# Graph layer with low-rank FFN: the fold of the hidden layer moved from TensorE to VectorE, and the order around it changed

## The edit

The folding product, a float32 matmul that added the two halves of partitions of the hidden layer, goes. `hidden_parts` on ScalarE copies 64 partitions x 256 columns, VectorE adds the other 64 partitions to them and then the two halves of columns, and Gelu reads SBUF and writes PSUM. The neighbours' product stands 9 matmuls into the product and no longer ahead of it, `turn_y` at 22, `ffn_in` at 29, `ffn_out` at 43, `turn_x` at 48 (the end); the first three tiles have cuts of their own (`EARLY`). On VectorE the statistics stand ahead of `mix`, the sums of the hidden layer behind the coefficients, and `result` between the two halves of `add_bias`. On ScalarE `relu` stands ahead of `transposed`, and `high_part` ahead of `hidden_parts`. On GpSimd the low transposed part is that of the tile one step older, and stands right behind the residual. The hunks that only declare a one-element tile `pause` and semaphores are left out.

```diff
--- before.py
+++ after.py
@@ -40,8 +40,9 @@
     YB = 2
     BIG = 1000.0
     ROOT = -256.0 / 3.0
-    LINKS = 9
-    CUTS = (12, 19, 36, 40)
+    LINKS = 8
+    CUTS = (9, 22, 29, 43, 48)
+    EARLY = ((12, 26, 26, 48, 48), (10, 15, 15, 30, 48), (11, 25, 29, 44, 48))
     WIN = 4
     FIRST = [min(max((CN * c + CN // 2 + P // 2) // P - WIN // 2, 0), NT - WIN) for c in range(CH)]
     PIECES = 5
...
@@ -119,12 +120,14 @@
         uv2_a = sb("uv2_a", [P, D], F32R)
         uv2_b = sb("uv2_b", [P, D], F32R)
         b1_t = sb("b1_t", [P, 1], F32)
-        h_sum = sb("h_sum", [P, P], F32)
-        h_t = sb("h_t", [P, P], F32)
+        h_two = sb("h_two", [P, 2 * P], F32)
+        h_lo, h_half = h_two[0:FF, :], h_two[FF:P, :]
+        fold = h_two[:, 0:P]
+        h_all = sb("h_all", [P, P], F32)
+        h_sum = h_all[FF:P, :]
         h_a = sb("h_a", [P, P], F32R)
         h_b = sb("h_b", [P, P], F32R)
         ident = sb("ident", [P, P], F32)
-        fold = sb("fold", [P, P], F32)
         below = sb("below", [P, P], F32)
         ones = sb("ones", [P, 1], F32)
         iota_t = sb("iota_t", [P, 2 * HT], F32)
...
@@ -188,6 +192,7 @@
         ps_z = ctx.enter_context(nc.psum_tensor("ps_z", [P, D], F32))
         ps_t = ctx.enter_context(nc.psum_tensor("ps_t", [P, D], F32))
         ps_q = ctx.enter_context(nc.psum_tensor("ps_q", [P, D], F32))
+        h_t = ps_q[0:FF, H2:H2 + P]
         dinv_dram = nc.dram_tensor("dinv_dram", [P * NT, 1], F32, kind="Internal").ap()
 
 
...
@@ -463,6 +468,9 @@
                     tm, tj = tile(m, j, -1)
                     if exists(tm, tj):
                         residual(tm, tj)
+                    tm, tj = tile(m, j, -2)
+                    if exists(tm, tj):
+                        low_transposed(tm, tj)
                     tm, tj = tile(m, j, 1)
                     if over and exists(tm, tj):
                         general(tm, tj)
...
@@ -473,9 +481,6 @@
                     tm, tj = tile(m, j, 2)
                     if exists(tm, tj):
                         low_rows(tm, tj)
-                    tm, tj = tile(m, j, -1)
-                    if exists(tm, tj):
-                        low_transposed(tm, tj)
 
                 steps(pool, step)
 
...
@@ -571,26 +576,26 @@
 
                 t = number(m, j)
                 act.wait_ge(h_ps, t + 1)
-                wait(act, h_folded, t)
-                act.copy(h_sum[:, :], ps_q[:, 0:P]).then_inc(h_parts, 1)
+                wait(act, h_summed, t)
+                act.copy(h_lo[:, :], ps_q[FF:P, 0:2 * P]).then_inc(h_parts, 1)
 
             def hidden(m, j):
                 t = number(m, j)
-                act.wait_ge(h_folded, t + 1)
-                wait(act, h_ready, t * 2)
-                act.activation(h_t[:, :], ps_q[:, H2:H2 + P], ACT.Gelu_apprx_tanh, bias=b1_t[:, :],
+                act.wait_ge(h_summed, t + 1)
+                wait(act, out_ready, t)
+                act.activation(h_t, h_sum[:, :], ACT.Gelu_apprx_tanh, bias=b1_t[FF:P, :],
                                scale=1.0).then_inc(h_gelu, 1)
 
             def hidden_high(m, j):
                 t = number(m, j)
                 act.wait_ge(h_gelu, t + 1)
                 wait(act, q_ps, t)
-                act.copy(h_a[:, :], h_t[:, :]).then_inc(h_hi, 1)
-                act.copy(h_b[0:FF, :], h_t[0:FF, :]).then_inc(h_ready, 1)
+                act.copy(h_a[0:FF, :], h_t)
+                act.copy(h_b[0:FF, :], h_t).then_inc(h_hi, 1)
 
             def step(m, j):
-                order = [(-2, hidden_parts), (1, high_part), (-2, hidden), (-2, hidden_high), (-1, normalise), (2, high_rows),
-                         (2, own_rows), (-1, transposed), (0, relu)]
+                order = [(1, high_part), (-2, hidden_parts), (-2, hidden), (-2, hidden_high), (-1, normalise), (2, high_rows),
+                         (2, own_rows), (0, relu), (-1, transposed)]
                 if isinstance(m, int) and number(m, j) == -1:
                     order = [(1, high_part), (2, high_rows), (2, own_rows)]
                 for shift, what in order:
...
@@ -764,9 +769,17 @@
                 dve.wait_ge(g_in[j], m * 16 + 16)
                 for h in range(2):
                     ins = dve.bn_stats(ln_st[:, 2, h, :], g_t[:, j, h * H2:(h + 1) * H2])
-                return ins
-
-            def coefs(m, j, measured=False):
+                ins.then_inc(measured, 1)
+
+            def second_statistics(m, j):
+
+                t = number(m, j)
+                dve.wait_ge(x1_ready, t + 1)
+                for h in range(2):
+                    ins = dve.bn_stats(ln_st[:, 0, h, :], x1_t[:, j, h * H2:(h + 1) * H2])
+                ins.then_inc(f_measured, 1)
+
+            def coefs(m, j):
 
 
                 ft, fj = tile(m, j, -1)
...
@@ -776,26 +789,12 @@
                 start = (number(m, j) + 2) * LINKS
                 which = range(0 if ffn else 1, 3 if ahead else 1)
                 cols = slice(which[0], which[-1] + 1)
-                if measured:
-                    link = links(coef_link, start + 1)
-                    dve.wait_ge(coef_link, start + 1)
-                else:
-                    link = links(coef_link, start)
-                    if ahead:
-                        ins = statistics(am, aj)
-                    if exists(*tile(m, j, -2)):
-                        hidden_sum(*tile(m, j, -2))
-                    if ffn:
-                        dve.wait_ge(x1_ready, ft + 1)
-                        for h in range(2):
-                            ins = dve.bn_stats(ln_st[:, 0, h, :], x1_t[:, fj, h * H2:(h + 1) * H2])
+                if ffn:
+                    dve.wait_ge(f_measured, ft + 1)
                 if ahead:
-                    wait(dve, nb_sum, t - B + 1)
-                if not measured:
-                    link(ins)
-                if ahead:
-                    dve.tensor_scalar(spread[:, aj, :], iota_1[:, :], nb_row[:, bass.ds(t, 1)], None,
-                                      ALU.is_equal).then_inc(spread_ready, 1)
+                    dve.wait_ge(measured, t + 1)
+                dve.memset(pause[:, :], 0.0)
+                link = links(coef_link, start)
                 for c in which:
                     ins = dve.bn_aggr(ln_mv[:, c, :], ln_st[:, c, :, :])
                 link(ins)
...
@@ -805,13 +804,18 @@
                     dve.tensor_scalar(f_sc[:, fj, :], ln_y[:, 0:1], 1.0 / ROOT, None, ALU.mult)
                     dve.scalar_tensor_tensor(f_bi[:, fj, :], ln_mv[:, 0, 0:1], -1.0 / ROOT, ln_y[:, 0:1], ALU.mult,
                                              ALU.mult).then_inc(f_coef, 1)
-                if ahead:
-                    dve.wait_ge(d_in[aj], am * 16 + 16)
-                    dve.tensor_scalar(g_sc[:, aj, :], ln_y[:, 2:3], 1.0 / ROOT ** 3, g_dinv[:, aj:aj + 1], ALU.mult,
-                                      ALU.mult).then_inc(g_coef, 1)
-                    dve.tensor_scalar(x_sc[:, aj, :], ln_y[:, 1:2], own_sc[:, bass.ds(t, 1)], None, ALU.mult)
-                    dve.scalar_tensor_tensor(x_bi[:, aj, :], ln_mv[:, 1, 0:1], own_bi[:, bass.ds(t, 1)], ln_y[:, 1:2],
-                                             ALU.mult, ALU.mult).then_inc(x_coef, 1)
+            def row_coefs(m, j):
+
+                t = number(m, j)
+                dve.wait_ge(d_in[j], m * 16 + 16)
+                wait(dve, nb_sum, t - B + 1)
+                dve.tensor_scalar(spread[:, j, :], iota_1[:, :], nb_row[:, bass.ds(t, 1)], None,
+                                  ALU.is_equal).then_inc(spread_ready, 1)
+                dve.tensor_scalar(g_sc[:, j, :], ln_y[:, 2:3], 1.0 / ROOT ** 3, g_dinv[:, j:j + 1], ALU.mult,
+                                  ALU.mult).then_inc(g_coef, 1)
+                dve.tensor_scalar(x_sc[:, j, :], ln_y[:, 1:2], own_sc[:, bass.ds(t, 1)], None, ALU.mult)
+                dve.scalar_tensor_tensor(x_bi[:, j, :], ln_mv[:, 1, 0:1], own_bi[:, bass.ds(t, 1)], ln_y[:, 1:2],
+                                         ALU.mult, ALU.mult).then_inc(x_coef, 1)
 
             def neighbour_rows(m, j):
 
...
@@ -825,24 +829,33 @@
 
                 t = number(m, j)
                 dve.wait_ge(h_parts, t + 1)
-                dve.tensor_tensor(h_sum[:, :], ps_q[:, P:2 * P], h_sum[:, :], ALU.add).then_inc(h_summed, 1)
+                wait(dve, h_gelu, t)
+                dve.tensor_tensor(h_half[:, :], ps_q[0:FF, 0:2 * P], h_lo[:, :], ALU.add).then_inc(h_halves, 1)
+                dve.wait_ge(h_halves, t + 1)
+                dve.tensor_tensor(h_sum[:, :], h_half[:, 0:P], h_half[:, P:2 * P], ALU.add).then_inc(h_summed, 1)
 
             def hidden_low(m, j):
                 t = number(m, j)
                 dve.wait_ge(h_hi, t + 1)
-                dve.tensor_tensor(h_a[FF:P, :], h_t[FF:P, :], h_a[FF:P, :].bitcast(F32),
+                dve.tensor_tensor(h_a[FF:P, :], h_t, h_a[0:FF, :].bitcast(F32),
                                   ALU.subtract).then_inc(h_ready, 1)
 
-            def add_bias(m, j):
```

(112 more changed lines are left out.)

## The program it belongs to

```python
x = x + gnn(layernorm(x), src, dst, W, b)
x = x + ffn(layernorm(x), U1, V1, b1, U2, V2, b2)

def layernorm(x):                       # eps = 1e-5, over the 1024 columns
    return (x - mean(x)) / sqrt(var(x) + eps)

def gnn(x, src, dst, W, b):
    n = x.shape[0]                      # 10000 nodes
    src, dst = concat(src, arange(n)), concat(dst, arange(n))
    deg = segment_sum(ones, dst, n)
    dinv = rsqrt(deg)
    h = x @ W                           # (10000, 1024) @ (1024, 1024), float32
    out = segment_sum(h[src] * (dinv[src] * dinv[dst])[:, None], dst, n) + b
    return relu(out)

def ffn(x, U1, V1, b1, U2, V2, b2):     # 1024 -> 256 -> 64 -> 256 -> 1024
    H = gelu((x @ U1) @ V1 + b1)
    return (H @ U2) @ V2 + b2
```

## The kernel as it stood

| what | value |
|---|---|
| time, median of 3 | 1302.23 us (1302.07 to 1302.30) |
| the profiled execution: own time, span | 1301.74 us, 1300.3 us |
| TensorE busy (PE) | 1250.3 us, 96% |
| VectorE busy (DVE) | 1058.3 us, 81% |
| GpSimd busy (POOL) | 771.7 us, 59% |
| ScalarE busy (ACT) | 704.9 us, 54% |
| granted TensorE clock, mean | 0.984 |
| TensorE's waits for GpSimd's low transposed part (L418) | 7.0 us in 2 waits, longest 4.4 us |
| TensorE's waits for the low part of the hidden layer (L833) | 4.3 us in 2 waits, longest 3.2 us |
| TensorE's waits for the low rows of the neighbours (L411) | 11.0 us in 3 waits, longest 7.5 us |

### Its profile

One profiled execution on the slowest core, in us unless ns is written; L12 is line 12 of the kernel. 1 busy time (PEld: TensorE's weight loads), 2 busy tenths in 40 slices (PEclk: granted clock), 3 DMA queues, 4 the chain that ended last, 5 costly groups with the idle time before them and its releaser, 6 DMA issues. The chain is left out here.

```text
span 1300.3 us, 21605 instructions
## 1 busy us (share of the span) xinstructions
PE 1250.3 (96%) x6530; PEld 1056.4 (81%) x6530; DVE 1058.3 (81%) x2782; ACT 704.9 (54%) x888; POOL 771.7 (59%) x590
## 2 busy tenths in 40 slices
PE   4689999999999999999999999999999999999994
PEld 4478888888888888888888888888888888888883
DVE  8878888888888888888888888888888888888852
ACT  3336555555555555555555555555555555555542
POOL 6556655666666556666665566666655666666432
PEclk9799999999999999999999999999999999999996
DMA  6212222222222222222222222222222222222101
GB/s 234 85 33 90 94 81 78 82 92 83 81 87 95 86 78 80 97 80 81 80 95 89 86 79 94 84 78 81 94 91 83 82 93 88 82 80 92 43 33 37
DMA packets 39959, 109.98 MB, mean 85 GB/s; under 512 B 12428, under 2 KB 13516, under 8 KB 39926
## 3 DMA queue, kind: packets, MB, share of 16 engines
q1 hardware_dynamic: 26022, 89.03, 18.5%
q0 software_dynamic: 13904, 20.55, 5.3%
HBM read 89.48 MB, written 41.00 MB: 100 GB/s over the span
## 5 line engine op out<-in xcount | busy, mean ns | idle before, releaser
L1058 PE MATMUL ps_z<-w_lo,yt_hi 128*128 128x512 f32 x1264 | 508.1, 402 | 0.0
L1058 PE MATMUL ps_z<-w_hi,yt_hi 128*128 128x512 f32 x1264 | 504.5, 399 | 2.5 <-DVE yt_lo L873 2.4
L1058 PE MATMUL ps_z<-w_hi,yt_lo 128*128 128x512 f32 x1264 | 495.6, 392 | 0.0
L411 POOL TENSOR_TENSOR gn_r<-shared,in_tile 128x1024 fp32r<-128x1024 f32 x79 | 189.0, 2392 | 354.5 <-issue 282.2
L1058 PEld LDWEIGHTS ps_z<-w_hi,yt_hi 128*128 128x128 f32 x1264 | 238.1, 188 | 55.4 <-DVE yt_lo L873 2.8
L1058 PEld LDWEIGHTS ps_z<-w_hi,yt_lo 128*128 128x128 f32 x1264 | 238.7, 189 | 47.1
L1058 PEld LDWEIGHTS ps_z<-w_lo,yt_hi 128*128 128x128 f32 x1264 | 239.0, 189 | 40.4
L418 POOL TENSOR_TENSOR xt_r<-shared,xt_r 128x1024 fp32r<-128x1024 f32 x79 | 190.3, 2409 | 112.6 <-ACT shared L568 112.6
L845 DVE TENSOR_TENSOR shared<-ps_z,shared 128x512 f32<-128x512 f32 x158 | 109.2, 691 | 125.7 <-PE ps_z L1058 125.7
L426 POOL TENSOR_TENSOR shared<-shared 128x1024 f32<-128x1024 f32 x79 | 189.3, 2396 | 0.0
L559 ACT ACTIVATE shared<-shared,f_bi,f_sc 128x1024 f32<-128x1024 f32 x79 | 98.3, 1245 | 116.3 <-DVE f_bi L806 116.3
(11 more groups left out here) (178 smaller groups left out, 1777.3 us busy)
## 6 DMA issues: line engine op xcount, KB each, us to landing
shared<-in_x SPq DMA_DIRECT2D x78, 512.0 KB, 3.2
out<-shared SPq DMA_DIRECT2D x78, 512.0 KB, 2.6
shared<-in_L_gnn_W SPq DMA_DIRECT2D x8, 512.0 KB, 3.6
shared<-in_x,idx_src POOLq DMA_INDIRECT x79, 4.3
g_dinv<-dinv_dram,idx_dinv POOLq DMA_INDIRECT x79, 3.1
shared<-in_L_ffn_U SPq DMA_DIRECT2D x1, 1024.0 KB, 7.1
shared<-in_L_ffn_V SPq DMA_DIRECT2D x1, 1024.0 KB, 10.7
shared<-in_L_gnn_b SPq DMA_DIRECT2D x1, 512.0 KB, 5.0
```

The costliest lines, as they stand in the source:

```text
L411: pool.tensor_tensor(gn_r[:, :], gn_t, gn_hi_t.bitcast(F32), ALU.subtract).then_inc(gn_lo, 1)
L1058: mm = pe.matmul(ps_z[:, h * H2:(h + 1) * H2], y_part, w_part, start=(k == 0 and part == 0), stop=last)
```

## Timing with the edit

The edit saved 1.4% of the run time.

The changed kernel takes 1283.30 us (median of 4, 1282.67 to 1283.98) against 1302.19 us (4 runs beside it): 18.9 us less, ratio 0.9855, interval 0.9838 to 0.9872. The span fell from 1300.3 to 1281.1 us, by 19.2 us.

The account below looks back on a forecast made before the run. TensorE, busy throughout at a granted clock of 1.00, bounds the kernel. 1302.2 us less 18 us for the folds gives 1284; the beginning may give back 2 us and the end costs about 1: 1283 us, range 1277 to 1292.

Parts of the forecast that it names:

- The fold's price: On TensorE: two product matmuls with the fold between take 0.69 us, less 0.46, so the fold costs 0.23 us.
- The sum: Over all tiles on TensorE: the folding product leaves, 79 tiles x 0.23 = 18 us less, giving 1284 us.
- The other TensorE blocks only change places: In each tile on TensorE: only the folding product leaves; the reordered blocks starve TensorE nowhere, no stall in the steady state.
- The start: At the beginning: the first tiles' own cuts may give back 2 us.
- The slack: Between the FFN's input and output products: 14 product matmuls, 3.2 us, of which the work between needs about 2.8 us.
- The way to the other side: VectorE reaches the hidden layer's low part 0.3 us per tile late, TensorE waits, 1308 us; chance of slower 0.06.
- The other slacks: In each tile: the second half of the bias has about 0.4 us of slack, GpSimd's parts over 1 us.
- VectorE's load: On VectorE: the old sum of 0.29 us becomes two, about 0.35 us more per tile; it has room.
- The end: At the kernel's end: the residual now stands ahead of the low transposed part, which costs about 1 us.

## Afterwards

### Why the prediction held, and where its terms missed

**The cause.** TensorE is busy without a gap from the third tile to the last, and the fold was a float32 matmul on it. With a matmul of its size put back into the changed kernel, its result unused, the time is 1301.71 us: the whole gain of 18.9 us is gone. With the fold left out of the old kernel and nothing else moved, it is 1281.69 us. So the fold's time on TensorE is the gain. The rearrangement adds nothing to it (1283.30 us with both): by stretches of the traces it gives 4.6 us at the start, against the kernel before, and costs 3.2 us in the tiles and 1.4 us at the end, against the old order without the fold. The old kernel without the fold also leaves out the sum of the two halves of partitions, so no run shows whether the old order would have hidden VectorE's two sums.

**The fold's price.** Read from the trace of before as 0.23 us per tile, from the distance between starts and not from the matmul's own duration. It measured 0.231 us in the new order and 0.245 us in the old. The Trainium skill, "FP8 and Floating Point Precision", section TensorE Precision Notes, states that a true float32 matmul makes four passes through the array. The trace agrees in the sum only: 128 float32 columns cost 0.23 us, as much as a float32r matmul of 512 columns. But it records two matmuls and not four, 0.14 us from their first start to the next block, and the rest of the 0.23 us is the matmul behind them, which takes 0.31 us to its successor. So no run here counts the passes.

**The sum: first miss.** The tile was to shorten by the fold's whole price, 18 us in 79 tiles, so 17.7 us in the 77 tiles between the start and the end. It went from 15.310 to 15.107 us, 15.6 us in 77 tiles. "The other TensorE blocks only change places" failed by 0.04 us per tile: the old order without the fold takes 15.065 us. In the traces this isn't one gap: about 0.017 us lie on the four distances around the neighbours' product (0.232 us on average, 0.228 in the old order), about 0.009 us behind the first matmul of the FFN's output product, about 0.009 us where the FFN's input product and `turn_y` no longer stand side by side, and the rest is spread thin. Why they grow was not isolated.

**The start: second miss.** Forecast were 2 us less, from the first tiles' own cuts. It brought 5.0 us, less 0.4 ahead of the first product, and not through the cuts: without them the time is 1282.95 us. The 5 us are TensorE's wait for the low rows of tile 2's neighbours (3.30 us in the wait column, 3.5 us between starts) and the clock of 1.2 GHz behind it (1.5 us), which are gone. Moving TensorE's blocks of the first tile in the old kernel gave 1301.29 us: a wait of 1.75 us, with the lower clock behind it, stood in tile 0 instead, and the end of tile 1's step came 0.9 us earlier. Putting the neighbours' product of tile 2 behind 9 matmuls of the product as well gave 1302.96 us. The traces show what VectorE's order does. VectorE of before, then of after, scaling the neighbour rows of tile 1 and measuring the rows of tile 2:

```profile
57.94 1.23 DVE L873 TENSOR_TENSOR yt_lo<-ps_t,yt_hi 128x1024 fp32r<-128x1024 f32 x1 [0.73 <-ACT yt_hi L548]
...
61.73 0.81 DVE L821 TENSOR_SCALAR shared<-shared,ln_mv,g_sc 128x1024 f32<-128x1024 f32 x1
66.96 1.28 DVE L867 SCALAR_TENSOR_TENSOR shared<-ps_a,dinv,shared 128x1024 f32<-128x1024 f32 x1 [4.43 <-PE ps_a L1015]
68.16 1.28 DVE L763 BATCH_NORM_STATS2 ln_st<-shared 128x6 f32<-128x512 f32 x2
```

```profile
58.35 1.22 DVE L886 TENSOR_TENSOR yt_lo<-ps_t,yt_hi 128x1024 fp32r<-128x1024 f32 x1 [0.45 <-ACT yt_hi L553]
59.49 0.80 DVE L825 TENSOR_SCALAR shared<-shared,ln_mv,g_sc 128x1024 f32<-128x1024 f32 x1
60.21 1.28 DVE L768 BATCH_NORM_STATS2 ln_st<-shared 128x6 f32<-128x512 f32 x2
```

After, the coefficients are done ahead of the y split, so the scaling follows it at once, 2.24 us earlier; and the statistics of tile 2 fill the idle time in front of the mix. So GpSimd makes the low rows of tile 2 two microseconds earlier. Before, then after:

```profile
75.34 2.36 POOL L411 TENSOR_TENSOR gn_r<-shared,in_tile 128x1024 fp32r<-128x1024 f32 x1 [6.45 <-issue]
```

```profile
73.32 2.41 POOL L416 TENSOR_TENSOR gn_r<-shared,in_tile 128x1024 fp32r<-128x1024 f32 x1 [6.68 <-issue]
```

They land at 75.73 us. The product of tile 1 begins at 73.90 us, so in its old place ahead of it the neighbours' product would still have waited about 1.8 us, an estimate from these two times; behind the first matmuls of the product, at 76.59, it doesn't wait. The new place alone gained nothing, so by the traces the start takes both, the place and VectorE's order. VectorE's new order alone was not run, and ScalarE's and GpSimd's orders changed with it, so this is read from the traces and not shown by a run.

**The misses cancel.** The forecast took off 2.1 us too much in the 77 tiles and 0.5 us too much at the end, and 2.6 us too little at the start; that left the total 0.3 us off. A total as close as that is luck: the mechanism was right, and the terms were off by up to 2.6 us.

**The slack.** Forecast was that 2.8 of 3.2 us would be used ahead of the output product. 2.92 of 3.21 were, 0.29 us were left, and TensorE never waited there in the steady state. The way to the other side was priced at 0.3 us of lateness, 1308 us. With the output product 0.69 us earlier the kernel took 1327.16 us: on average 0.48 us of lateness and 0.10 us of a slower restart in each tile. So the danger was real, and its price per tile would have been larger than the lateness. The other slacks, too, were near the forecast: the second half of the bias had 0.67 us (0.4 forecast), GpSimd's low rows 0.83 us (over 1 forecast) and its low transposed part 2.03 us, read in the tile at 640 us.

**VectorE's load.** Forecast 0.35 us more per tile, measured 0.42 + 0.29 - 0.29 = 0.42 us for the sums (VectorE's whole load rose by about 0.5 us per tile). TensorE never waited for it in the steady state.

**The end.** Forecast were 1 us more for the new order and 0.5 us less for the last two folds, 0.5 us together; measured was 1.0 us more. The old order without the fold takes 28.59 us over this stretch and the new one 29.98, so the new order costs 1.4 us there. The residual of the last tile now stands ahead of the low transposed part, and TensorE waits for it. GpSimd and TensorE, timeline of after:

```profile
1252.38 2.34 POOL L431 TENSOR_TENSOR shared<-shared 128x1024 f32<-128x1024 f32 x1 [8.95 <-ACT shared L558]
...
1254.68 2.34 POOL L423 TENSOR_TENSOR xt_r<-shared,xt_r 128x1024 fp32r<-128x1024 f32 x1
...
1257.08 2.07 PE L1098 MATMUL ps_q<-xt_r,uv 128*128 128x256 f32 x8 [5.72 <-POOL xt_r L423]
```

### What to carry to other kernels

Where one engine is busy without a gap, price a piece of its work by the distance between the starts around it, with and without the piece, including the slower restart behind it; that price times the count was the gain here, less 0.04 us per tile that the new order cost. Work moved to VectorE made TensorE wait nowhere as long as it landed in time, so follow that engine's queue and find the one link with the least slack: here it was 0.29 us, and an output product 0.69 us earlier made 1327 us of 1283. Split a result by stretch even where the total comes out as forecast, because misses of opposite sign can hide in it.

### What the runs showed of the hardware

- A wait in the middle of a dense stream cost more than its length: 0.44 us of lateness made 0.56 us, since the second matmul behind it came 0.35 us and not 0.23 us later, with the granted clock at 1.00 throughout. The profile's wait column showed 0.28 us. In the kernel with the output product three matmuls earlier this came in three tiles of four; in the fourth the lateness was 0.61 us.
- The float32r matmul behind a float32 block (the fold or a block of transposes) takes 0.31 us to its successor and not 0.23 us; one small float32 matmul of 0.14 us is thus worth 0.22 us. Behind the FFN's input product, which is float32r, it takes 0.23 us.
- At the start, behind a gap of 3.30 us on TensorE, the granted clock was 0.52 from 78 to 81 us, and the next seven starts were 0.45 us apart on average and not 0.23 us, which cost 1.5 us. Behind a gap of 1.75 us, with the first tile's blocks moved, it was 0.66 from 66 to 70 us.
